# One loop of 20-step chunks for a graph layer's logits, segment maxima and aggregation, in place of three stages

## The diff under test

The three stages of a layer become one, `edges`, which walks the 880 steps in 44 chunks of 20. VectorE takes the steps in pairs: one add for k, one for v, one product and one reduction for two steps. v + e stays in a ring of 40 steps in SBUF. After each chunk its logits are transposed by TensorE, and the maxima are found by scans that start from the state that the chunk before left; a node that runs over a chunk's edge gets a maximum so far, and what is already summed for it is rescaled. ScalarE takes the exponentials, multiplies v by them (four activations of 64 columns and one of 4 per step), and the aggregation's matmul runs 36 steps behind the logits. GpSimd forms the offsets of the aggregation's one-hot matrices, ScalarE turns them into ones and zeros. There is one accumulator, which shares its tensor with q: block b is summed in slot b while q of block b is in slot b + 1. A multiply-add with a flag starts a block anew, so the accumulators are not cleared first. `plan` writes the scans' penalties to DRAM, and each chunk loads its own. `nodes` and `finish` read the accumulator in its new layout.

```diff
+T, HT, LAG, RV = 20, 10, 36, 40
+A = D + H
+CA = C + 1
-    z.NT += -(z.NT + z.NB - 1) % 16
+    z.NT += -(z.NT + z.NB - 1) % 40
...
+        s_store, s_tr, s_ev, s_w, s_bb, s_r0, s_pst = (st.sem(n) for n in ("s_store", "s_tr", "s_ev", "s_w", "s_bb", "s_r0", "s_pst"))
+            sp.dma_start(bb[:, :], g.tabD[1, :].partition_broadcast(P)).then_inc(s_bb, 16)
+            sp.dma_start(g.r0D.rearrange("(j p) -> p j", p=P), rel[:, :, 0], allow_slow_non_contiguous=True).then_inc(s_r0, 16)
+            sp.wait_ge(s_r0, 16)
+            sp.dma_start(r0[:, :], g.r0D.partition_broadcast(P)).then_inc(s_bb, 16)
+            sp.wait_ge(s_w, 1)
+            for o, t in enumerate((kp, kn)):
+                sp.dma_start(g.penD.rearrange("(p u) k e -> p u k e", p=P)[:, :, o, :], t[:, :].rearrange("p (u e) -> p u e", e=P)).then_inc(s_pst, 16)
+                sp.dma_start(g.whD[o, :].rearrange("(p u) -> p u", p=P), wh[:, o, :]).then_inc(s_pst, 16)
+            sp.wait_ge(s_pst, 64)
+            for o, t in enumerate((kp, kn)):
-                link(nc.vector.tensor_scalar(pen[:, :], t[:, :], -1.0, FAR, ALU.add, ALU.mult))
-                link(nc.vector.tensor_reduce(wp[:, o:o + 1], pen[:, :], AX, ALU.min))
-            link(nc.vector.tensor_copy(wp4[:, :, :], wp[:, :].unsqueeze(2).to_broadcast([P, 2, H])))
+                link(nc.vector.tensor_scalar(t[:, :], t[:, :], -1.0, FAR, ALU.add, ALU.mult))
+                link(nc.vector.tensor_reduce(wh[:, o, :], t[:, :].rearrange("p (u e) -> p u e", e=P), AX, ALU.min))
-            nc.vector.tensor_copy(g.pen_row[:, :, :], pw[:, :, :])
+            dve.wait_ge(s_bb, 32)
+            link(nc.vector.tensor_tensor(g.flag[:, 1:NSP], bb[:, 1:NSP], bb[:, 0:NSP - 1], ALU.is_equal))
+            link(nc.vector.memset(g.flag[:, 0:1], 0.0))
+            link(nc.vector.tensor_scalar(g.oc[:, :], r0[:, 0:z.NS:T], g.part[:, 0:1], None, ALU.is_equal))
-                nc.tensor.transpose(pw[:, o, :], wp4[:, o, :], g.ident[:, :]).then_inc(s_wt, 1)
+
+
+def heads(ap, form):
+
+    return ap.rearrange(form, h=H)
...
-def logits(nc, z, g, layer, a):
...
-def seg_max(nc, z, g, layer):
...
-def aggregate(nc, z, g, layer):
...
+def edges(nc, z, g, layer, a):
+    NS, NCH = z.NS, z.NS // T
+    with Stage(nc, f"edge{layer}") as st:
...
+        ea = st.sb("ea", [EP, HT, 2, P])
+        kb = st.sb("kb", [P, 2, HT * P], U8)
...
+        oht = st.sb("oht", [P, 2, HT * P])
...
+        kv = st.sb("kv", [P, HT, 2 * D])
+        kj = st.sb("kj", [P, 2, 2, D])
+        vj = st.sb("vj", [P, RV, D])
+        prod = st.sb("prod", [P, 2, 2, D])
+        Lc = st.sb("Lc", [P, 2, H, 32])
+        pen = st.sb("pen", [P, 2, 2, P])
+        wp = st.sb("wp", [P, 2, 2, T])
...
+        ex = st.sb("ex", [P, 2, H, 32])
+        oh = st.sb("oh", [P, 2, HT, P])
+        w = st.sb("w", [P, 4, A])
+        ps = st.ps("ps", [P, 4, 2 * D])
+        pa = st.ps("pa", [P, 2, 2 * D])
+        pm = st.ps("pm", [P, 2, 2 * D])
+        MT, MTr, ET, FM = pm[:, 0, 0:P], pm[:, 0, P - 1::-1], pm[:, 1, 0:P], pm[:, 0, D:D + H]
...
+        NM = 12
+        block = st.block()
+        def chunks(eng, chunk, after=2):
+            for c in range(4):
+                chunk(c, c % 2, c // 2, None)
+            with eng.Fori(2, NCH // 2) as i:
+                kept = chunk(2 * i, 0, i, None)
+                chunk(2 * i + 1, 1, i, kept)
+            for c in range(NCH, NCH + after):
+                chunk(c, c % 2, c // 2, None)
+        def main(c):
+            return not isinstance(c, int) or c < NCH
+        def lagged(c, j):
+            return not isinstance(c, int) or 0 <= c * T + j - LAG < NS
+        def closed(c):
+            return not isinstance(c, int) or 0 < c <= NCH
+        @block.sync
+        def _(sp):
+            sp.dma_start(We[:, :, :], a[f"We{layer}"].rearrange("(c p) n -> p c n", p=EP)).then_inc(s_we, 16)
+            def keys(half, h):
+                need(sp, s_oht, half - 1)
+                sp.sem_inc(s_spare, 1)
+                sp.dma_start(kb[:, h, :], g.relD[bass.ds(half * HT, HT), :].rearrange("s e -> (s e)").partition_broadcast(P)).then_inc(s_kb[h], 16)
+            keys(0, 0)
+            def chunk(c, p, u, kept):
+                for j in range(T):
+                    s = c * T + j
+                    if j % HT == 0:
+                        tiles = table(nc, sp, g.tab[0:1, bass.ds(s, HT)], z.NT - 1)
+                    if j == 4:
+                        keys(2 * c + 1, 1)
+                    if j == 14 and (not isinstance(c, int) or c + 1 < NCH):
+                        keys(2 * c + 2, 0)
+                    if j == 10:
+                        need(sp, s_m, NM * (c - 1) - 1)
+                        sp.sem_inc(s_spare, 1)
+                        for h in range(H):
+                            sp.dma_start(pen[32 * h:32 * h + 32, p, :, :], g.penD[bass.ds(c * T, 32), :, :]).then_inc(s_pen[p], 16)
+                        sp.dma_start(wp[:, p, :, :], g.whD[:, bass.ds(c * T, T)].partition_broadcast(P)).then_inc(s_pen[p], 16)
+                    need(sp, s_pe, s - HT + 1)
+                    sp.dma_start(ea[:, j % HT, :, :].rearrange("p c e -> p (c e)"),
+                                 a["ea_t"][bass.ds(tiles[j % HT], 1), :, :].rearrange("o p n -> (o p) n")).then_inc(s_ea[j % HT], 16)
+            chunks(sp, chunk, after=0)
+        @block.gpsimd
+        def _(pool):
+            def offsets(m, par):
+                need(pool, s_ape, HT * m - HT)
+                nc.gpsimd.tensor_tensor(oh[:, par, :, :], g.free[:, :].unsqueeze(1).to_broadcast([P, HT, P]),
+                                        g.relS[:, bass.ds(m * HT, HT)].unsqueeze(2).to_broadcast([P, HT, P]), ALU.subtract).then_inc(s_off, 1)
+            def chunk(c, p, u, kept):
+                for j in range(T):
+                    h = j // HT
+                    if main(c):
+                        if j % HT == 0:
+                            need(pool, s_vj, (c - 1) * HT + (h + 1) * (HT // 2))
+                            nc.gpsimd.tensor_copy(ix[:, h, :], g.srcS[:, bass.ds(c * T + j, HT)]).then_inc(s_ix, 1)
+                            pool.wait_ge(s_ix, 2 * c + h + 1)
+                            pool.sem_inc(s_step, 1)
+                        if j % 2 == 0:
+                            need(pool, s_vj, c * HT + j // 2 - 4)
+                            pool.sem_inc(s_step, 1)
+                        nc.gpsimd.indirect_dma_start(
+                            out=kv[:, j % HT, :], out_offset=None, in_=g.kvD,
+                            in_offset=bass.IndirectOffsetOnAxis(ap=ix[:, h, j % HT:j % HT + 1].bitcast(U32), axis=0),
+                        ).then_inc(s_kv[j % HT], 16)
+                    if j % HT == 4 and lagged(c, j + 2):
+                        offsets(2 * c - (3 if j < HT else 2), 1 if j < HT else 0)
+            chunks(pool, chunk)
+        @block.scalar
+        def _(act):
+            act.wait_ge(s_np, 1)
+            def keyed(half, u, h):
+                act.wait_ge(s_kb[h], 16 * u + 16)
+                need(act, s_pe, (half - 1) * HT)
+                nc.scalar.activation(oht[:, h, :], kb[:, h, :], ACT.Abs, bias=npart[:, 0:1]).then_inc(s_far, 1)
+                act.wait_ge(s_far, half + 1)
+                nc.scalar.activation(oht[:, h, :], oht[:, h, :], ACT.Relu, bias=g.ones[:, 0:1], scale=-1.0).then_inc(s_oht, 1)
+            keyed(0, 0, 0)
+            def onehot(m, par):
+                act.wait_ge(s_off, m + 1)
+                nc.scalar.activation(oh[:, par, :, :], oh[:, par, :, :], ACT.Abs).then_inc(s_abs, 1)
+                act.wait_ge(s_abs, m + 1)
+                nc.scalar.activation(oh[:, par, :, :], oh[:, par, :, :], ACT.Relu, bias=g.ones[:, 0:1], scale=-1.0).then_inc(s_oh, 1)
+            def chunk(c, p, u, kept):
+                for j in range(T):
+                    if j % HT == 2 and lagged(c, j + 4):
+                        onehot(2 * c - (3 if j < HT else 2), 1 if j < HT else 0)
+                    if j == 4 and main(c):
+                        keyed(2 * c + 1, c, 1)
+                    if j == 9 and closed(c):
+                        act.wait_ge(s_dl, c)
+                        nc.scalar.activation(fe[:, :], dl[:, :], ACT.Exp, scale=C ** -0.5).then_inc(s_fe, 1)
+                    if j == 14 and (not isinstance(c, int) or c + 1 < NCH):
+                        keyed(2 * c + 2, c + 1, 0)
+                    if j == 15 and closed(c):
+                        act.wait_ge(s_et, c)
+                        nc.scalar.activation(ex[:, 1 - p, :, 0:T], ET.rearrange("p (h s) -> p h s", h=H)[:, :, 0:T], ACT.Exp, scale=C ** -0.5).then_inc(s_ex, 1)
+                    if lagged(c, j):
+                        n = c * T + j - LAG
+                        x, slot = (p if j < 16 else 1 - p), (p * T + j + 4) % RV
+                        k = (j + 4) % T
+                        if j == 16:
+                            act.wait_ge(s_ex, c)
+                        need(act, s_ape, n - 3)
```

(244 more changed lines are left out.)

305 lines of the change are left out of this document (7 added, 298 removed).

## The computation

```python
q = (x @ Wq + bq).reshape(n, H, C)
k = (x @ Wk + bk).reshape(n, H, C)
v = (x @ Wv + bv).reshape(n, H, C)
e = (edge_attr @ We).reshape(-1, H, C)
kj = k[src] + e
vj = v[src] + e
logits = jnp.einsum('ehc,ehc->eh', q[dst], kj) / np.sqrt(C)
m = jax.lax.stop_gradient(jax.ops.segment_max(logits, dst, num_segments=n))
ex = jnp.exp(logits - m[dst])
denom = jax.ops.segment_sum(ex, dst, num_segments=n)
a = ex / (denom[dst] + 1e-16)
agg = jax.ops.segment_sum(vj * a[:, :, None], dst, num_segments=n)
return agg.reshape(n, H * C) + x @ Ws + bs
```

## Where the time went without the edit

| | |
|---|---|
| time, median of 3 runs (lowest, highest) | 5501.48 us (5497.98, 5506.85) |
| the profiled execution: its time, its span | 5528.9 us, 5527.1 us |
| PE, PEld (weight load), DVE, ACT, POOL busy | 78%, 60%, 70%, 29%, 51% of the span |
| mean granted TensorE clock | 0.903 of full speed |
| data moved | 1378.56 MB, 249 GB/s over the span |
| layer 1: first edge matmul, last stage's end | about 470 us, 2379 us |
| layer 2: first edge matmul, last stage's end | about 2613 us, 4536 us |

### Profiler output for the unedited kernel

How to read it: one execution, slowest core, us unless ns; L and a number is a source line. 1 busy time by engine, 2 the same in 40 slices (tenths; PEclk the granted TensorE clock), 3 DMA queues, 4 the chain that set the end, 5 groups by cost and what they waited for, 6 DMA issues and landing times. The chain is left out here.

```text
span 5527.1 us, 100584 instructions
## 1 busy us (share of the span) xinstructions
PE 4308.8 (78%) x18184; PEld 3337.3 (60%) x18185; DVE 3866.8 (70%) x9462; ACT 1622.5 (29%) x3397; POOL 2798.6 (51%) x3446
## 2 busy tenths in 40 slices
PE   4977999999997488878999999999478853149970
PEld 2556788777776366633778777777356643126650
DVE  4446888888887788854888888888688887212222
ACT  0121111111111488811112111111078851013320
POOL 1014666666664477700666666666277754430015
PEclk9988999999999799989999999999699985569995
DMA  3468999999999466634999999999566653522225
GB/s 90 139 218 288 355 359 358 350 357 355 350 356 307 146 235 233 234 130 148 357 354 358 358 355 354 353 360 353 174 217 232 234 175 100 183 92 64 64 79 153
DMA packets 868599, 1378.56 MB, mean 249 GB/s; under 512 B 92069, under 2 KB 702437, under 8 KB 840134
## 3 DMA queue, kind: packets, MB, share of 16 engines
q1 hardware_dynamic: 401926, 556.03, 31.5%
q0 software_dynamic: 154544, 502.26, 26.0%
q10 hardware_dynamic: 312080, 319.73, 16.7%
HBM read 1027.26 MB, written 350.41 MB: 249 GB/s over the span
## 5 line engine op out<-in xcount | busy, mean ns | idle before, releaser
L829 PE MATMUL logits_ps<-logits_We,logits_ea 112*128 112x256 f32 x7040 | 1885.6, 391 | 203.8 <-DVE logits_prod L853 181.7
L782 POOL DMA_INDIRECT logits_kv<-kvD,logits_ix x1760 | 1671.0, 949 | 654.0 <-issue 472.2
L829 PEld LDWEIGHTS logits_ps<-logits_We,logits_ea 112*128 112x128 f32 x7040 | 1361.3, 195 | 457.2 <-DVE logits_prod L853 225.5
L848 DVE TENSOR_TENSOR logits_kvj<-logits_kv,logits_ps 128x512 f32<-128x512 f32 x1760 | 1181.6, 676 | 390.3 <-DMA vjD<-logits_kvj 337.1
L832 PE MATMUL logits_ps<-acc,logits_oht 128*128 x3520 | 1080.2, 388 | 0.0
L1058 PE MATMUL agg_ps<-agg_w,agg_oh 128*128 128x260 f32 x3520 | 844.3, 393 | 175.6 <-DVE acc L1073 140.4
L795 ACT ACTIVATE logits_far<-logits_kb,logits_npart 128x1024 f32<-128x1024 uint8 x220 | 252.7, 1149 | 2168.2 <-issue 1025.6
L1007 POOL TENSOR_TENSOR agg_w<-agg_vb,L 128x256 f32<-128x256 f32 x1100 | 762.3, 724 | 229.7 <-PE agg_ps L1058 144.2
L1058 PEld LDWEIGHTS agg_ps<-agg_w,agg_oh 128*128 128x128 f32 x3520 | 612.3, 189 | 407.5 <-DVE acc L1073 261.6
L832 PEld LDWEIGHTS logits_ps<-acc,logits_oht 128*128 128x128 f32 x3520 | 689.5, 196 | 101.6 <-issue 1.4
L853 DVE TENSOR_TENSOR logits_prod<-logits_kvj,logits_ps 128x256 f32<-128x256 f32 x1760 | 721.7, 410 | 0.0
(11 more groups left out here) (228 smaller groups left out, 2869.7 us busy)
## 6 DMA issues: line engine op xcount, KB each, us to landing
vjD<-logits_kvj ACTq DMA_DIRECT2D x220, 1024.0 KB
agg_vb<-vjD SPq DMA_DIRECT2D x220, 1024.0 KB
logits_ea<-ea_t_dram SPq DMA_DIRECT2D x1760, 112.0 KB
logits_kv<-kvD,logits_ix POOLq DMA_INDIRECT x1760, 6.3
logits_kb<-relD SPq DMA_DIRECT2D x220, 128.0 KB
kvD<-nodes_kvs ACTq DMA_DIRECT2D x98, 256.0 KB
xsD<-mix_zr POOLq DMA_DIRECT2D x27, 512.0 KB
exp_xr<-xsD SPq DMA_DIRECT2D x108, 128.0 KB
```

The lines of the kernel that those rows point to most:

```text
L782: nc.gpsimd.indirect_dma_start(out=kv[:, j, :], out_offset=None, in_=g.kvD, in_offset=bass.IndirectOffsetOnAxis(ap=ix[:, h, j % HT:j % HT ...
L829: nc.tensor.matmul(ps[:, j % HT, 0:D], ea[:, j, c, :], We[:, c, :], start=(c == 0), stop=(c == 1))
L848: nc.vector.tensor_tensor(kvj[:, j // HT, j % HT, :, :], kv[:, j, :].rearrange("p (w d) -> p w d", w=2), ps[:, j % HT, 0:D].unsqueeze(1).t ...
```

## Measured

The edit cost 10.7% of the run time.

The kernel after takes 6093.91 us (median of 8 runs, 6088.26 to 6099.81), against 5504.16 us before in the same comparison (5497.8 to 5511.51). The ratio is 1.107, with a 95% interval of 1.106 to 1.108: slower by 590 us, where 5330 us was forecast and 5560 us was the end of the range.

A forecast was written before the change was run, and what follows sets the result against it. VectorE's 1.82 us at 90% busy was to make a fused step 2.0 us; 880 steps plus the tail give 1820 us a layer against 1909. The sum was 5501 - 180 + 10 = 5330 us, range 5080 to 5560 us.

The forecast's parts named there:

- the sum: Fused loop: each engine's work per step added up from both stages, VectorE the largest at 1.82 us.
- TensorE would need 1.77 us a step: Fused loop: 1.29 us from the logits stage plus 0.48 us from the aggregation, 1.77 us a step.
- ScalarE would need about 1.7 us a step: Fused loop: 1.1 us, plus 0.58 us for four 1280-column passes per ten steps, about 1.7 us.
- GpSimd would need 1.6 us a step: Fused loop: a gather every 1.25 us and a 1280-column offset pass, 1.6 us a step.
- DMA would have room: Fused loop: DMA has room, since v + e is neither stored nor loaded.
- VectorE would need 1.82 us a step: Fused loop: 1.57 us of paired operations and accumulations plus 0.25 us of scans and small operations, 1.82 us.
- VectorE's term: VectorE's work per fused step, 1.82 us, the largest of the engines.
- the small operations of a chunk: VectorE: about 20 scans and small operations a chunk, estimated at 0.25 us each, 0.25 us a step.
- The busiest engine would fill 90% of a step: Fused loop: 92% and 87% in the old stages, so 90%; 1.82/0.90 = 2.0 us a step.
- The added loads and stores ahead of the layers: The plan's added loads and stores give back about 10 us.
- the tail of the 36-step lag: End of each layer: the lag of 36 steps adds about 40 us.
- The strongest way to end slower: VectorE's scans and ScalarE's one-hot bursts stop TensorE every chunk: 2.25 us a step, about 5730 us; chance of slower 0.20.

## Afterwards

### Why the prediction was wrong

The kernel got slower by 590 us because ScalarE, in the middle of every 20-step chunk, waits for about 12 us for the end of VectorE's scans before it may go on weighing. With this one exponential put four steps later in ScalarE's order, the small VectorE operation that reads it moved along, and everything else as it was, the kernel took 5671.3 us in place of 6093.91 us: 422 us. Two costs on VectorE that the sum did not have make the fused loop lose even then, against 5495 us before: it stands for 3.4 us a chunk at register loads, and an instruction that rescales the accumulator is held up for 2 us a chunk beside a pass of GpSimd.

Point by point:

- TensorE would need 1.77 us a step. Right: in undisturbed stretches its steps recur every 1.74 us.
- ScalarE would need about 1.7 us a step. Right in size: 328 of 500 us busy at 2.46 us a step is 1.61 us. Its load was not the cause: with one head of four weighed its busy time fell to 198 of 500 us, and the kernel still took 6024.68 us.
- GpSimd would need 1.6 us a step, DMA would have room. Neither set the pace: GpSimd's gathers waited for VectorE for 439 of 1000 us, its offset pass took 2.33 us and not the 3.5 us that 0.35 us a step stood for, and the DMA share was 0.57.
- VectorE would need 1.82 us a step. Right as to its own work, too small as to what the step costs it. Its busy time was 386/500 of 2.46 us, 1.90 us a step, of which 0.10 us is the hold-up in the next point, and it stood a further 0.17 us a step at its register loads (69.2 us of 1000): 2.07 us. The loads of the block numbers were in no term of the sum; before, they lay in the aggregation stage. With constants in their place the kernel took 5836.17 us, 258 us less, and 258 us less again with the exponential moved as well (5671.3 to 5413.26 us).
- Within VectorE's term, the small operations of a chunk were taken at 0.25 us each. Most take between 0.12 and 0.47 us, but the rescaling of the accumulator has a median of 2447 ns. It starts beside GpSimd's offset pass and ends 0.3 us behind it. With that pass cut to 1 column in 128 it takes 429 ns in each of its 88 places, and the kernel took 5941.57 us, 152 us less.
- The busiest engine would fill 90% of a step, so that a step takes 2.0 us. This is the step of the prediction that failed, together with the 0.25 us that VectorE's term lacked (2.07 - 1.82). VectorE did its work for 77% of the time, and with its register loads it was occupied for (1.90 + 0.17)/2.46 = 84%. By an estimate from these numbers, 2.07 us at 90% would have made 2.30 us a step and about 5820 us; the kernel took 6093.91 us. What kept VectorE below 90% was ScalarE's stop at the exponential: with that moved, VectorE was busy for 431 and at register loads for 39 of 500 us, 94%. So 90% could be reached in this loop, but not with this order. The share had been taken from two stages in which one engine led and the others followed with eight banks of PSUM in between. In the fused loop the rings are four banks and four weights, and each engine's fixed order crosses the others' once a chunk. The timeline shows ScalarE's four weights used up during its stop; that a deeper ring would have hidden the stop is not shown, as no run changed a ring.
- The added loads and stores ahead of the layers, 10 us, were about right: the first edge matmul came at about 478 us, where it came at 470 us before. So was the tail of the 36-step lag, 40 us a layer: the last matmul of the edge features starts at 5045.6 us and the last weighing at 5094.0 us, 48 us later.
- The strongest way to end slower was named as scans that wait on each other and bursts of one-hot passes, for 5730 us. The scans were in it, though not by waits of their own: an activation that had been put too early waited for their end. The bursts of one-hot passes were not: with the exponential moved and the bursts left, TensorE's waits for weights are gone. The size was off by 360 us.

The timeline of the kernel after shows the rescaling (VectorE's instruction) start beside the offset pass (GpSimd's):

```profile
1519.51 2.34 POOL L852 TENSOR_TENSOR edge_oh<-free,relS 128x1280 f32<-128x1280 f32 x1
1519.62 2.53 DVE L1026 TENSOR_TENSOR acc<-acc,edge_fn 128x260 f32 x1 [0.15 <-DVE edge_fn L1017]
```

How an activation of 0.2 us costs 422 us can be read from TensorE's timeline behind ScalarE's stop:

```profile
1500.70 0.71 PE L959 MATMUL edge_pa<-edge_w,edge_oh 128*128 128x260 f32 x2 [3.71 <-ACT edge_w L919]
1503.45 2.07 PE L936 MATMUL edge_ps<-edge_We,edge_ea 112*128 112x256 f32 x4 [2.04 <-DVE edge_prod L1052]
```

TensorE stood 3.71 us without weights, then 2.04 us without free banks, since VectorE had waited too. The four matmuls behind it took 2.07 us where they take 1.03 us otherwise. The windows give the granted clock there and after it:

```profile
1503.40:1508.60 5.20, 5.15 (x12) 4.16 (x13) 0.48 (x1) 5.17 (x13) 0.75 (x2) 0.50 0.42 123
1509.80:1518.00 8.20, 8.20 (x40) 7.19 (x39) 7.80 (x16) 6.74 (x31) 3.80 (x4) 1.00 0.59 166
```

At 0.50 of full speed, the level of 1.2 GHz, TensorE did 12 matmuls in 5.2 us; at 1.00, the level of 2.4 GHz, 40 in 8.2 us. So the stop is paid twice, once in waiting and once in slower matmuls behind it. In 1000 us of the kernel after, TensorE waited 68.3 + 37.7 = 106 us for weights and products. With the exponential moved these waits are gone, while its waits for its own register loads rose from 18.7 to 56.5 us (most likely the stops had covered them); and the granted clock rose from 0.90 to 0.96. How much of the 422 us is waiting and how much is clock was not taken apart. A chunk went from 49.2 to 44.0 us (the subtraction of the maxima recurs from 1044.09 to 1968.84 us, 21 chunks).

The rescaling's hold-up agrees with what the Trainium skill, "SBUF — State Buffer", section "SBUF: two separate sides", states: VectorE and GpSimd have one port pair in common, it is locked for a whole instruction, and a VectorE operation with two inputs in SBUF is held up by a GpSimd operation that reads SBUF. The traces agree on both sides: the rescaling reads two SBUF operands and went from 429 to 2447 ns, while the accumulation, with one operand in SBUF and one in PSUM, never took over 486 ns in 1760 places. A short scan with two inputs in SBUF went the same way: 253 ns as a rule, and 649 ns once the register loads were taken away and it came to start beside a pass in every chunk.

For the register load, "DMA: Bandwidth & Descriptors" of the Trainium skill, section "Latency and other measured facts", gives a floor of about 600 ns. By that, as an estimate, the five loads of two chunks would cost VectorE 1.5 us a chunk. The trace agrees for the eight numbers of the kernel before (597 ns), but the measurements of the kernel after differ on both sides: the shortest load took 348 ns, the median 1059 ns and the longest 2320 ns, and VectorE stood for 3.4 us a chunk.

With the exponential moved, constants in place of VectorE's register loads and the narrow offset pass, all three, the kernel took 5175.88 us, 154 us below the forecast and 6% below the kernel before, with TensorE busy for 93% and VectorE for 91% of the time. So the place of one activation and two side costs on VectorE took away more than the gain that was expected. That kernel adds every step to one block and has no proper one-hot matrices for the aggregation, so its time shows what the costs are worth together and is not that of a kernel that could be used. What stays open is the last piece between 39.0 us a chunk there and TensorE's 35 us; some of it is TensorE's own register loads, 55 us in 1000 or 2.1 us a chunk, which were not taken away in any run.

### What to carry to other kernels

When stages are fused, sum each engine's work, but then walk each engine's order against the others': a small operation that waits for the end of another engine's chain holds up everything behind it, and belongs as late in the order as its reader allows. A busy share that was read in a stage with one leading engine holds for a fused loop only once that order is right: here the fullest engines reached 77 to 80% with the exponential too early, and over 90% with the order and the two side costs mended. Count loads of registers as work of the engine that needs them, and look for VectorE operations with two SBUF operands that start beside a long GpSimd pass; when a cost ahead of one of them is taken away, look again at what it starts beside.

### What the runs showed of the hardware

- VectorE's register loads differed with the count of numbers and with their place. The loads of eight numbers before had a median of 597 ns and took at most 855 ns. The fused loop's are of 4, 6 and 10 numbers, five in two chunks, and their times repeat: 0.35 us for four, 0.82 us for six, and for ten 1.06 us at one place of a chunk and 2.3 us at the other, which stands in the middle of the chunk's scans. Why the same load takes 1.06 us here and 2.3 us there stays open; the narrow offset pass did not change it (median 1059, longest 2327 ns), so it is not GpSimd's pass that slows it. The rows of the kernel after, in ns:

```profile
L102 DVEq TENSOR_LOAD <-tab x224: 348/1059/2320, 538.4 to 5085.4; - x112
```

and of the kernel before:

```profile
L99 DVEq TENSOR_LOAD <-tab x220: 594/597/855, 1870.5 to 4516.1; - x110
```

- Four ScalarE activations of 64 columns one behind another take 1.05 us though one of them lasts 333 ns, so they start (1.05 - 0.33)/3 = 0.24 us apart (the forecast took 0.22 us); the one of 4 columns behind them adds only about 0.1 us.
- GpSimd's subtraction of 1280 columns took 2.33 us, 1.8 ns a column, where its product of 256 columns before took 0.70 us of busy time, 2.7 ns a column.
